# Cross-attention and experts on eight cores: key chunks, stores and first heads rearranged, small VectorE operands in PSUM

### Which function is being tuned?

```python
x = x + tanh(g_xattn) * xattn(layernorm(x), ctx)
x = x + tanh(g_ffn) * ffn(layernorm(x))

def xattn(x, cond):                      # 16 heads of 16, 6404 context rows of 256
    q = (x @ Wq + bq) / sqrt(16)
    k, v = split(cond @ Wkv + bkv)
    q = fq_sym(q, axis=-1)               # scale = max|.| / 127 by row and head
    k = fq_sym(k, axis=-1)
    v = fq_sym(v, axis=rows)             # one scale by column
    p = fq_unsigned(softmax(q @ k.T))    # scale = max / 255
    return (p @ v) @ Wp + bp

def ffn(h):                              # 64 experts, top 8, and a shared one
    ...
```

### What does the change do?

- Small results of VectorE (the keys' maxima amax in most chunks, the query's maxima, the value maxima vcol) are kept in free columns of the PSUM bank pq; the scale of the query is formed from the PSUM column.
- The context is laid out on the host by chunk, so that a partition's row is contiguous, and Wkv likewise. Raw chunks have three buffers in place of two.
- The context loads stay on SP; the stores of transposed keys and of the query are issued by ScalarE.
- Heads 0 and 1 are copied to kT from turned in SBUF, chunk by chunk (near); later heads come from kT_parts as before.
- The zero rows of kT and qT are written by GpSimd at the start. The bias and Wp preparations on GpSimd move to heads 8 and 9.
- Chunk 0 is loaded, split and projected in two halves; the low part of the first half is made by VectorE alone. The key bias is loaded to 3 rows in place of 128.
- The layer norm of x, its transposition and the query projection move to later chunks.

```diff
+RAW = 3
+NEAR = 2
...
             def load(c):
-                if c >= 2:
-                    sp.wait_ge(lo0_ready, c - 1)
-                    sp.wait_ge(lo1_ready, c - 1)
-                sp.dma_start(ctxc[:, c % 2, :, 0:width(c)],
-                             ctx_view[:, :, c * KC:c * KC + width(c)]).then_inc(ctx_in[c % 2], 16)
-
-            def store(c):
-                sp.wait_ge(turned_taken, c + 1)
-                sp.dma_start(kT_d[:, :, :, c * KC:c * KC + width(c)].rearrange("g p t n -> p t g n"),
-                             turned[:, c % 2, :, :, 0:width(c)]).then_inc(stored[c % 2], 16)
+                if c >= RAW:
+                    sp.wait_ge(lo0_ready, c - RAW + 1)
+                    sp.wait_ge(lo1_ready, c - RAW + 1)
+                w = width(c)
+                sp.dma_start(ctxc[c % RAW][:, :, 0:w],
+                             io["ctx"][c * D * KC:c * D * KC + D * w].rearrange("(p k n) -> p k n", p=P, k=KD)
+                             ).then_inc(ctx_in[c % RAW], 16)
+
+            def near(c):
+                if c == 0:
+                    sp.wait_ge(made, 4)
+                sp.wait_ge(turned_taken, c + 1)
+                w = width(c)
+                for u in range(NEAR):
+                    sp.dma_start(kT[0:QR, u, c * KC:c * KC + w],
+                                 turned[u * HD:(u + 1) * HD, c % 2, :, 0, 0:w]).then_inc(near_in[c % 2], 16)
...
-            load(0)
+            sp.dma_start(ctxc[0][:, :, 0:D], first[:, :, 0:D]).then_inc(first_in, 16)
+            sp.dma_start(bk, io["bkv"][:, 0:D].broadcast_to([PARTS, D])).then_inc(bk_in, 16)
+            sp.dma_start(ctxc[0][:, :, D:KC], first[:, :, D:KC]).then_inc(ctx_in[0], 16)
             sp.dma_start(ident[:, :], io["eye"]).then_inc(bk_in, 16)
-            sp.dma_start(bk[:, :], io["bkv"][:, 0:D].broadcast_to([P, D])).then_inc(bk_in, 16)
             load(1)
...
-            for c in range(2, NC):
+            for c in range(RAW, NC):
                 load(c)
                 if c >= 4:
-                    store(c - 4)
+                    near(c - 4)
                 if c == 8:
-                    sp.wait_ge(q_taken, 1)
-                    for part in range(PARTS):
-                        sp.dma_start(qT_d[:, :, part, :].rearrange("g p n -> p g n"),
-                                     qturn[:, :, :]).then_inc(q_stored, 16)
...
-            for u in range(2):
-                load_head(u, 0, HEADW)
-            for c in range(NC - TAILS, NC):
-                sp.wait_ge(turned_taken, c + 1)
-                for part in range(PARTS):
-                    sp.dma_start(kT[part:QR:PARTS, 0, c * KC:c * KC + width(c)],
-                                 turned[0:HD, c % 2, part, 0, 0:width(c)]).then_inc(tails_in[c - NC + TAILS], 16)
-                if c == NC - TAILS:
-                    store(c)
-            for c in range(NC - TAILS + 1, NC):
-                store(c)
-            for c in (NC - 2, NC - 1):
-                sp.wait_ge(stored[c % 2], 16 * (c // 2 + 1))
-            load_head(1, HEADW)
-            for u in range(2, 4):
-                load_head(u)
-            load_head(4)
+            for c in range(NC - 4, NC):
+                near(c)
+            for b in range(2):
+                sp.wait_ge(stored[b], 16 * len(range(b, NC, 2)))
+            for u in range(2, 5):
+                load_head(u)
...
         def _(pool):
             pool.memset(ones[:, :], 1.0).then_inc(made, 1)
+            pool.memset(bk3[:, :].bitcast(U32), 0).then_inc(made, 1)
+            pool.memset(qT[:, :, :].rearrange("p a n -> p (a n)").bitcast(U32), 0).then_inc(made, 1)
+            pool.memset(kT[:, :, :].rearrange("p a n -> p (a n)").bitcast(U32), 0).then_inc(made, 1)
...
         def _(act):
+            def store(c):
+                act.wait_ge(turned_taken, c + 1)
+                act.dma_start(kT_d[:, :, :, c * KC:c * KC + width(c)].rearrange("g p t n -> p t g n"),
+                              turned[:, c % 2, :, :, 0:width(c)]).then_inc(stored[c % 2], 16)
...
         def _(dve):
+            dve.wait_ge(hi_first, 1)
+            nc.vector.tensor_tensor(ctx_lo[:, 0, :, 0:D], ctxc[0][:, :, 0:D], ctx_hi[:, 0, :, 0:D].bitcast(F32),
+                                    ALU.subtract).then_inc(lo_first, 1)
             split_low(0)
...
+                peak = amax_near if 5 <= c < NC - 1 and c != 7 else amax
...
-                kst.then(nc.vector.tensor_reduce(amax[:, 0:n * H], ph, AX.X, ALU.max, apply_absolute_value=True))
-                kst.then(nc.vector.tensor_scalar(scale[:, 0:n * H], amax[:, 0:n * H], 1.0 / 127.0, QMIN, ALU.mult, ALU.max))
+                kst.then(nc.vector.tensor_reduce(peak[:, 0:n * H], ph, AX.X, ALU.max, apply_absolute_value=True))
+                kst.then(nc.vector.tensor_scalar(scale[:, 0:n * H], peak[:, 0:n * H], 1.0 / 127.0, QMIN, ALU.mult, ALU.max))
...
-            vs.then(nc.vector.tensor_reduce(vcol[:, :], vm[:, :, :], AX.X, ALU.max))
-            vs.then(nc.vector.tensor_scalar(sv[:, :], vcol[:, :], 1.0 / 127.0, QMIN, ALU.mult, ALU.max))
+            vs.then(nc.vector.tensor_reduce(vcol, vm[:, :, :], AX.X, ALU.max))
+            vs.then(nc.vector.tensor_scalar(sv[:, :], vcol, 1.0 / 127.0, QMIN, ALU.mult, ALU.max))
```

More of the change, by code:

```diff
@@ L51 @@
 PIECE = 2 * EG * I
-ZEROS = 6
 EARLY, LATE = 7, 8
@@ L55 @@
 BEFORE = 4
+SPARE = 8
 SETS = 9
@@ L191, in program @@
                 stage |= place_psum(stack, specs)
-        x, ident, identb, ones, bk3, bv, sq, sv, vinv, vcol, vm = (
-            kept[n] for n in ("x", "ident", "identb", "ones", "bk3", "bv", "sq", "sv", "vinv", "vcol", "vm"))
+        x, ident, identb, ones, bk3, bv, sq, sv, vinv, vm = (
+            kept[n] for n in ("x", "ident", "identb", "ones", "bk3", "bv", "sq", "sv", "vinv", "vm"))
         stats, mv, ln, stats2, mv2, ln2, smax, nmax, bias, sums, rsum, last_sums = (
@@ L199, in program @@
             kept[n] for n in ("wp", "wps", "bp", "gates", "tgates", "router", "qT"))
[L200 to L203, removed]
+        turned, h, hT, wq, bq, qf, qint, qturn, qscale, qinv = (
+            pre[n] for n in ("turned", "h", "hT", "wq", "bq", "qf", "qint", "qturn", "qscale", "qinv"))
+        early = turned[0:PARTS, 1].rearrange("p a b n -> p (a b n)").bitcast(F32)
+        bk, bkr, bkl = (early[:, n * D:(n + 1) * D] for n in range(3))
+        ctxc = [pre[f"ctxc{n}"] for n in range(RAW)]
+        ctx_hi, ctx_lo, kq, kr1 = (pre[n] for n in ("ctx_hi", "ctx_lo", "kq", "kr1"))
         klo = [pre["klo0"], pre["klo1"]]
@@ L225, in program @@
             sem(n) for n in ("x_in", "wk_in", "wv_in", "bk_in", "bv_in", "q_in", "ffn_in"))
-        ctx_in = [sem("ctx_in0"), sem("ctx_in1")]
+        ctx_in = [sem(f"ctx_in{n}") for n in range(RAW)]
+        first_in, hi_first, lo_first = sem("first_in"), sem("hi_first"), sem("lo_first")
         made = sem("made")
@@ L244, in program @@
         heads_in = [sem("heads_in0"), sem("heads_in1")]
-        tails_in = [sem(f"tails_in{n}") for n in range(TAILS)]
+        near_in = [sem("near_in0"), sem("near_in1")]
         scored, copied, max_ready, bias_ready, exped = (
@@ L475, in _, with fold_gate, scale_wp @@
                                        1.0, 0.0, ALU.mult, ALU.add).then_inc(v_unpacked, 1)
+            def fold_gate():
+                pool.wait_ge(ffn_in, 16 * 5)
+                pool.wait_ge(tanhs, 1)
+                nc.gpsimd.tensor_scalar(bp[:, :], bp[:, :], tgates[:, 0:1], 0.0, ALU.mult, ALU.add).then_inc(xb_ready, 1)
+                pool.wait_ge(xb_ready, 1)
+                nc.gpsimd.tensor_tensor(bp[:, :], bp[:, :], x[:, :], ALU.add).then_inc(xb_ready, 1)
+            def scale_wp():
+                for k in range(KD):
+                    pool.tensor_scalar(wps[:, k, :], wp[:, k, :], sv[:, k:k + 1], 0.0, ALU.mult, ALU.add).then_inc(wps_ready, 1)
             pool.wait_ge(v_rounded_act, 3)
@@ L486, in _ @@
                     nc.gpsimd.tensor_scalar(*unpacking(u % 2, g), 1.0, 0.0, ALU.mult, ALU.add).then_inc(unpacked, 1)
+                if u == SPARE:
+                    fold_gate()
+                if u == SPARE + 1:
+                    scale_wp()
             pool.wait_ge(weighed, H - 2)
@@ L552, in _ @@
                     take_turned(1)
+                    store(1)
                 take_v(c)
+                if c == 1:
+                    act.wait_ge(hT_turned, 1)
+                    nc.scalar.copy(hT[:, :, :].rearrange("p k n -> p (k n)"), pq[:, 0:D]).then_inc(hT_ready, 1)
                 if c + CTXS < NC:
                     split_high(c + CTXS)
-                if c == 5:
+                if c == 6:
                     act.wait_ge(q_turned, 1)
@@ L559, in _ @@
                                    pq[:, 0:P].bitcast(BF16)).then_inc(q_taken, 1)
+                    act.wait_ge(q_taken, 1)
+                    for part in range(PARTS):
+                        act.dma_start(qT_d[:, :, part, :].rearrange("g p n -> p g n"),
```

(117 more changed lines are left out.)

91 lines of the change are left out of this document (35 added, 56 removed).

### Where does the old version spend its time?

How to read it: one execution, slowest core, us unless ns; L and a number is a source line. 1 busy time by engine, 2 the same in 40 slices (tenths; PEclk the granted TensorE clock), 3 DMA queues, 4 the chain that set the end, 5 groups by cost and what they waited for, 6 DMA issues and landing times.

```text
span 325.9 us, 6041 instructions; the slowest of 8 cores (316.4 to 325.9 us)
## 1 busy us (share of the span) xinstructions
PE 263.4 (81%) x2374; PEld 204.8 (63%) x2394; DVE 268.4 (82%) x457; ACT 212.1 (65%) x228; POOL 207.1 (64%) x149
## 2 busy tenths in 40 slices
PE   0659997899949999655788888888888768999996
PEld 0548786788848887332355555555555557878885
DVE  0787996999477998965999999999999996686641
ACT  2423434614153445992999999999999967676632
POOL 0428874775646666949788888778888881362321
PEclk9989999979978999995999999999999975999999
DMA  7740099963997249377488887745551019940000
GB/s 147 199 129 2 9 157 208 200 170 65 174 186 201 97 112 186 105 138 105 82 181 184 181 203 210 172 78 95 86 100 27 0 31 306 403 142 19 0 2 17
DMA packets 22044, 41.63 MB, mean 128 GB/s; under 512 B 3584, under 2 KB 16080, under 8 KB 21248
## 3 DMA queue, kind: packets, MB, share of 16 engines
q1 hardware_dynamic: 22016, 41.25, 56.7%
HBM read 30.95 MB, written 10.16 MB: 126 GB/s over the span
## 4 chain that ended last, share of the span: by engine, by line
DVE 43%; PE 31%; DMA 14%; ACT 6%; issue 3%; SPq 3%; POOL 0%; DVEq 0%; ACTq 0%; POOLq 0%
DVE s L1044 29%; DMA ctxc<-in_ctxT 9%; PE pacc L919 4%; PE pk L84 3%; PE pk L85 2%; PE pk L86 2%; DMA kT_parts<-turned 2%; DMA kT<-kT_parts 2%; PE pgu L86 2%; PE pgu L84 2%; PE pgu L85 2%; PE pv L86 2%; PE pv L84 2%; PE pv L85 2%; ACT e L585 2%
## 5 line engine op out<-in xcount | busy, mean ns | idle before, releaser
L1044 DVE TENSOR_SCALAR_CACHE_REDUCE s<-ps 128x1024 f32<-128x1024 f32 (+2 forms) x112 | 117.9, 1106 | 6.2 <-PE ps L776 6.2
L486 POOL TENSOR_SCALAR pT<-words 128x2048 bf16<-128x2048 uint8 (+1 forms) x56 | 86.8, 1575 | 20.5 <-ACT words L593 20.5
L585 ACT ACTIVATE e<-s,bias,sq 128x6404 uint8<-128x6404 f32 x15 | 85.9, 5725 | 8.2 <-DVE bias L1035 8.2
L776 PE MATMUL ps<-kT,qT 128*128 128x512 bf16 (+1 forms) x188 | 57.9, 382 | 26.4 <-DVE s L1044 11.9
L776 PEld LDWEIGHTS ps<-kT,qT 128*128 128x128 bf16 x208 | 13.4, 98 | 46.6 <-DVE s L1044 27.9
L523 ACT ACTIVATE vT<-pv,bv 128x512 f32<-128x512 f32 (+1 forms) x25 | 15.7, 675 | 41.4 <-PE pv L86 41.4
L430 POOL TENSOR_TENSOR kr<-kq 128x1024 f32<-128x1024 f32 (+1 forms) x13 | 24.3, 1869 | 27.7 <-DVE kq L994 27.6
L84 PE MATMUL pk<-wkv_hi,ctx_hi 128*128 128x256 f32 x94 | 32.8, 349 | 6.3 <-DVE kint L987 6.3
L814 PEld LDWEIGHTS po<-v,pT 128*128 128x128 bf16 (+1 forms) x832 | 27.5, 97 | 10.7 <-DVE pT L1066 2.7
L797 PE MATMUL pw<-ident,e 128*128 128x128 f32 x192 | 30.2, 282 | 3.0 <-ACT e L610 1.7
L797 PEld LDWEIGHTS pw<-ident,e 128*128 128x128 f32 x192 | 24.5, 145 | 12.8 <-ACT e L610 2.3
(11 more groups left out here) (183 smaller groups left out, 631.3 us busy)
## 6 DMA issues: line engine op xcount, KB each, us to landing
w<-in_experts SPq DMA_DIRECT2D x16, 768.0 KB, 7.9
kT_parts<-turned SPq DMA_DIRECT2D x12, 768.0 KB, 7.6
kT<-kT_parts SPq DMA_DIRECT2D x14, 600.4 KB, 6.4
ctxc<-in_ctxT SPq DMA_DIRECT2D x12, 512.0 KB, 9.2
kT<-kT_parts SPq DMA_DIRECT2D x2, 480.0 KB, 7.0
wkv<-in_Wkv SPq DMA_DIRECT2D x2, 256.0 KB, 7.0
kT_parts<-turned SPq DMA_DIRECT2D x1, 390.0 KB, 7.4
ctxc<-in_ctxT SPq DMA_DIRECT2D x1, 260.0 KB, 4.0
```

Source lines behind the costliest of these rows:

```text
L486: nc.gpsimd.tensor_scalar(*unpacking(u % 2, g), 1.0, 0.0, ALU.mult, ALU.add).then_inc(unpacked, 1)
L585: nc.scalar.activation(e8[:, u % 2, :], s[:, u % 2, :], ACT.Exp, bias=bias[:, u % 2:u % 2 + 1], scale=sq[:, u:u + 1], accum_out=sums[:, u: ...
L776: mm = nc.tensor.matmul(ps[:, piece_buffer(u, c), b - a:b - a + m], qT[:, u, :], kT[:, u % 2, b:b + m], start=True, stop=True)
L1044: nc.vector.tensor_scalar(s[:, j, a:a + w], ps[:, piece_buffer(u, c), 0:w], 1.0, None, ALU.mult, ALU.max, accum_out=smax[:, j, c:c + 1]).t ...
```

### How long did it take before?

| what | value |
|---|---|
| median of three runs | 328.22 us |
| profiled execution, its own time | 328.02 us |
| its span on the slowest core | 325.9 us |
| busy: TensorE, VectorE, ScalarE, GpSimd | 263.4, 268.4, 212.1, 207.1 us |
| key transposes of two chunks on TensorE in the chain of waits | begin at 111.92 and 119.48 us |
| value projection of chunk 1 ends | 35.6 us |
| last projection instruction | 127.8 us |
| first score copied by VectorE | 131.0 us |
| head 2's first score copied | 152.0 us |
| head 3's first score copied | 159.9 us |

### Did it help?

The edit saved 3.8% of the run time.

The kernel now takes 318.19 us (median of 4 runs, 315.81 to 321.58) where the kernel before took 328.65 us on the same chip: a ratio of 0.9619, 95% interval 0.9555 to 0.9682. The gain is 10.5 us; 18.5 were forecast. The ratio is taken from the fast runs alone (two of the four after the change were slow), and by it the gain is 12.5 us. The profiled execution took 316.97 us, and its slowest core spans 315.1 us (325.9 before).

A forecast was written before the change was run, and what follows sets the result against it. The prediction placed the lost time before the attention loop in the chain of waits, where undisturbed TensorE needs about 95 us. Its terms, 7 + 3 + 5 - 2 + 1.5 + 4 = 18.5 us, gave 310 us, range 301 to 319.

The forecast's parts named there:

- Chunk 9 is late because the sync queue waits for the query; its release gives 5 us with the half-speed clock: Before the attention loop: chunk 9, landing at 90.03 us, was issued late behind the query wait; estimated gain 5 us.
- Splitting chunk 0 and moving the layer norm give 7 us: Projection start: TensorE starts near 7 us, and chunk 1's value projection ends near 28 instead of 35.6: 7 us.
- With three raw buffers and the stores on ScalarE's queue the late chunks cost nothing: Context loads before the attention loop: late chunks 5 and 9 cost nothing any more, estimated 3 us and 5 us.
- Loads and stores must share 200 GB/s, minus 2 us: Context stage: loads and stores share 200 GB/s in less time, so 2 us of the gain is taken back.
- Small operations give 1.5 us: Near the last chunk: small scale from PSUM takes 195 ns, not 756 on average; with the value scale, 1.5 us.
- The handover gives 4 us: Handover to the heads: from SBUF head 1 waits for neither last store nor load; 4 of 5.8 us lost count.
- head 2 inherits that wait: Handover: head 2 takes over head 1's wait for store and load, so only 4 of the 5.8 us count.

### Why was the prediction right in direction and too large?

The main cause of the gain is that the load of context chunk 9 no longer stands behind the query's copy in the sync queue. Before, the load was issued at 80.28 us, behind a wait for the query that ended near 76 us; after, at 67.79. With that wait put back into the changed kernel it took 0.9948 of the time before instead of 0.9619, so 0.033 of 328.65 us, 10.8 us, went with it. The mechanism is VectorE's program order: the low part of chunk 9 stands ahead of the key quantisation of chunk 8, and VectorE stood still for 5.66 us before the change, 2.33 after it (both on the slowest core) and 11.72 with the wait put back.

The 10.8 us are an upper figure for the release: the change had also moved the query's steps one chunk later, so the wait put back was longer than the old one. Made alone in the kernel before, the release gave a ratio of 0.9844 (0.9755 to 0.9933), about 5 us. The rest is a lead of 6.3 us that other parts had won by chunk 7 and that the wait would have eaten: with it put back, chunk 7 is as early as in the changed kernel (71.8 us) and chunk 8 as late as before (89.6 against 89.1).

Point by point:

- *Chunk 9 is late because the sync queue waits for the query; its release gives 5 us with the half-speed clock.* Right, and this is the main cause; alone it measured about 5 us, with a wide interval (2.2 to 8.1). The clock was part of it: on the slowest core before, TensorE was busy only 3.77 of the 8 us from 88 to 96 us, behind the late chunk, and its products of 256 columns then took 0.21 us each, at 1.2 GHz, where they take 0.12 at 2.4. From 88 to 104 us the granted clock was 0.79 there, and 1.00 on the slowest core after the change. What the clock cost by itself no run separates.
- *Splitting chunk 0 and moving the layer norm give 7 us.* Mis-sized: about 3 us. The first projection began at 7.7 instead of 10.7 us, near the 7 that was forecast. But the value projection of chunk 1, which should have ended at 28 instead of 35.6 us, ended at 32.0 on the slowest core; the medians of the cores are 31.9 and 34.6. What was left out is VectorE's own work, read from the timelines. Before, TensorE stood 3.93 us for the layer norm's result h; after, it stood 2.94 us for the quantised keys of chunk 1:

```profile
20.41 0.41 PE L718 MATMUL pq<-ident,h 128*128 128x128 f32 x2 [3.93 <-DVE h L968]
```

```profile
23.89 0.36 PE L84 MATMUL pk<-wkv_hi,ctx_hi 128*128 128x256 f32 x1 [2.94 <-DVE kint L1034]
```

On VectorE, before the change (first of the two fences below, slowest core), the projection of chunk 0 had ended at about 16.5 us, but VectorE worked on the layer norm (the last of it is h) and on chunk 2's low part, and the key maximum began at 20.79. After it (second fence) the maximum comes first and the layer norm stands between the keys of chunks 1 and 2, with the maximum of chunk 2 at 30.36; on the median of the cores the maximum of chunk 0 is 4.8 us early and that of chunk 2 only 1.6. The layer norm is not all of it, as at the median core the projection of chunk 0 itself ended at 18.8 us before and 14.9 after. With chunk 0 whole the maximum came only 0.8 us later, so the halves are the small part; the place of the layer norm was not run alone.

```profile
18.84 1.43 DVE L968 TENSOR_SCALAR h<-x,mv,ln 128x256 f32<-128x256 f32 x1
20.19 0.68 DVE L944 TENSOR_TENSOR ctx_lo<-ctxc,ctx_hi 128x512 fp32r<-128x512 f32 x1
20.79 1.21 DVE L982 TENSOR_REDUCE amax<-pk_first 128x64 f32<-128x1024 f32 x1
```

```profile
14.85 1.22 DVE L1029 TENSOR_REDUCE amax<-pk_first 128x64 f32<-128x1024 f32 x1 [0.54 <-PE pk_first L702]
...
25.61 1.17 DVE L108 TENSOR_TENSOR ln<-ln 128x1 f32<-128x1 f32 x1
26.81 1.33 DVE L1013 TENSOR_SCALAR h<-x,mv,ln 128x256 f32<-128x256 f32 x1
...
30.36 1.21 DVE L1029 TENSOR_REDUCE amax<-pk 128x64 f32<-128x1024 f32 x1
```

- *With three raw buffers and the stores on ScalarE's queue the late chunks cost nothing.* This step failed. Chunk 5 still landed at 45.1 us, because its load stands behind the direct copies on the sync queue, which wait for the first transposed chunk until 35.96:

```profile
35.96 1.41 SPq L338 DMA_DIRECT2D kT<-turned  x2
37.46 1.47 SPq L328 DMA_DIRECT2D ctxc<-in_ctx  x1
```

Chunk 9 was still late too: from the key maximum of chunk 7 to that of chunk 8 the median core took 9.5 us and the next step 7.7. ScalarE idled 16.2 us before context chunks, against 24.0. Issuing the direct copies one chunk later in the queue took the idle time to 8.7 us, the step to chunk 8 to 8.0 and the time to 312.13 us. No run took back the third buffer, or the new layout of the context, alone. The queue of the stores didn't matter: with nine stores back on the sync queue the ratio was 0.9647 (0.9586 to 0.9709). The Trainium skill, page "DMA: Bandwidth & Descriptors", section "Issuing engines are not separate DMA queues", states that DMAs of all issuing engines run on the same 16 DMA engines and interleave; this run agrees: the time did not move, and a load's landing, 9.1 us before the stores were put back and 10.3 with them, was 9.9 us in a run that left them on ScalarE's queue.
- *Loads and stores must share 200 GB/s, minus 2 us.* Not told apart: a store's landing rose from 7.6 to 10.0 us, and no run changed the bytes.
- *Small operations give 1.5 us.* Their durations were right, 224 ns for the key scale from PSUM. The time wasn't: with all of them back in SBUF the ratio was 0.9605 (0.9551 to 0.9659), no loss. Up to chunk 7 they did count. Between the key maxima of chunks 4 and 7 the median core's VectorE had no idle time before the change, and that stretch took 27.4 us; it took 23.9 after the change and 25.7 with the small results back in SBUF. So 1.8 us were theirs, mainly by two operations of the query (1.60 and 1.87 us in SBUF, 0.17 and 0.42 from PSUM), and then VectorE waited for chunk 9 anyway. The Trainium skill, page "SBUF — State Buffer", section "Who interferes with whom", says that a tensor-scalar operation on SBUF data can need a port pair that GpSimd holds for a whole instruction; the trace fits, with 1011 ns for the value scale from SBUF, ending at 120.06 us as GpSimd's instruction ended at 120.04, and some 160 ns from PSUM.

The other 1.7 us of that stretch point to a part of the change that the forecast left out. Before, GpSimd wrote zeros to kT in these chunks, and on every core the three key scales began beside such a write and took as long as it (first two fences, slowest core). With the zeros written at the start, a key scale took 0.20 to 0.25 us there though it was in SBUF (third fence, small results back in SBUF). No run put these writes back.

```profile
62.85 0.99 POOL L452 MEMSET kT<- 128x1067 uint32 x1
```

```profile
62.94 0.95 DVE L983 TENSOR_SCALAR kscale<-amax 128x64 f32<-128x64 f32 x1
```

```profile
65.58 0.20 DVE L1030 TENSOR_SCALAR kscale<-amax 128x64 f32<-128x64 f32 x1
```

- *The handover gives 4 us.* Mis-sized, about 1: the lead of the median core grew from 8.8 us at head 0 to 9.8 at head 2. No run put the old handover back, so what it would have cost the changed kernel stays open. The forecast took the direct copies as free. The last of them, 24 KB, took 8.10 us beside two stores. Issued ahead of the stores they took 2.0 us and head 1 began 5.1 us earlier, but head 2 began 1.6 us later, since its keys go through DRAM: a store of 9.51 us, put off by the copies, and a load of 7.95 in a row. The forecast's own remark, that head 2 inherits that wait, was the stronger term.

### What carries over to other kernels?

A queue that issues loads in program order carries every wait that stands ahead of them: look first at which load is issued late and what the queue was waiting for, and only then at which queue it is. An in-order engine that prepares chunk c + 2 ahead of finishing chunk c + 1 hands a late chunk straight to work that doesn't need it, so a lead won earlier counts only where no such wait lies behind it. When one wait of a handover is removed, price the next one behind it before counting the gain.

### What did the runs show of the hardware?

A DMA of 24.4 KB beside stores of 768 and 390 KB from another queue took 6.6 us at the median and 8.1 for the last, and 2.0 us when issued ahead of them. Small as it was, it was not let through early. The delay of small VectorE operations on SBUF is not fixed: the key scale took 756 ns on average before the change, 612 after it in the chunks left in SBUF, and 353 with all small results in SBUF; beside a zero write of GpSimd of 0.99 us it took 0.95 us, and in the same chunk without that write 0.20.
